# A pre-norm transformer layer on eight cores: transposes of h by DMA, a rotation three steps later, row sums from the writing instruction

**Profile.** The page is one execution under the profiler, slowest core; times in us unless marked ns, Lnnn a source line. Parts: engine busy times, 40 slices in busy tenths (PEclk is TensorE's granted clock), DMA queues, the critical chain, the costliest instruction groups (busy, mean ns, idle before and its releaser), DMA issues.

```text
span 1652.9 us, 46503 instructions; the slowest of 8 cores (1641.8 to 1652.9 us)
## 1 busy us (share of the span) xinstructions
PE 1571.6 (95%) x18031; PEld 613.8 (37%) x18031; DVE 883.3 (53%) x1448; ACT 1428.2 (86%) x1466; POOL 202.2 (12%) x280
## 2 busy tenths in 40 slices
PE   3879899999999999999999999989999999999999
PEld 2542243234224323322432333222224445445444
DVE  5855565654665665466466546512536753353353
ACT  5969899999999999998998999999996686676670
POOL 0240001000100100000000000003410212003200
PEclk9989999999999999999999999999999999999999
DMA  9734323332432433342233234254222588329923
GB/s 256 246 70 83 65 63 80 92 75 56 107 73 58 95 83 71 72 98 68 57 80 81 65 81 98 59 175 159 104 97 96 105 184 145 84 77 196 225 65 153
DMA packets 79317, 173.40 MB, mean 105 GB/s; under 512 B 9984, under 2 KB 33920, under 8 KB 78080
## 3 DMA queue, kind: packets, MB, share of 16 engines
q1 hardware_dynamic: 48960, 113.53, 21.0%
q0 software_dynamic: 30144, 56.90, 20.9%
HBM read 146.54 MB, written 33.03 MB: 109 GB/s over the span
## 4 chain that ended last, share of the span: by engine, by line
PE 80%; ACT 3%; DVE 3%; DVEq 2%; issue 2%; DMA 1%; SPq 1%; ACTq 0%
PE ps_m L1128 17%; PE ps_m L1145 17%; PE ps_x L300 17%; PE ps_m L950 10%; PE ps_m L980 10%; PE ps_m L1156 6%; ACT pp L1307 3%; DMA swb<-raw 1%; PE ps_m L996 1%; PE ps_x L840 1%; PE ps_x L295 1%; SPq L350 1%; DVEq L1417 1%; DVEq L374 0%; DVE raw L335 0%
## 5 line engine op out<-in xcount | busy, mean ns | idle before, releaser
L1307 ACT ACTIVATE pp<-ps_m,biasM 128x1024 bf16<-128x1024 f32 x1024 | 1095.1, 1118 | 36.8 <-PE ps_m L1131 34.4
L1128 PE MATMUL ps_m<-qb,kb 64*128 64x512 bf16 x1024 | 396.5, 387 | 15.3 <-ACT pp L1307 10.2
L1145 PE MATMUL ps_m<-pp,vb 128*32 128x512 bf16 x4096 | 399.2, 390 | 0.3 <-DVE oraw L1338 0.3
L1131 PE MATMUL ps_m<-qb,kb 64*128 64x512 bf16 x1024 | 398.0, 389 | 0.0
L1128 PEld LDWEIGHTS ps_m<-qb,kb 64*128 64x128 bf16 x1024 | 94.6, 92 | 391.8 <-issue 391.6
L300 PE MATMUL ps_x<-XT,wqk 128*32 128x512 bf16 x2688 | 219.2, 387 | 19.6 <-DVE raw L335 19.6
L1156 PE MATMUL ps_m<-pp,mats 128*32 128x512 bf16 x2048 | 200.4, 381 | 0.0
L1145 PEld LDWEIGHTS ps_m<-pp,vb 128*32 128x32 bf16 x4096 | 99.9, 93 | 219.4 <-issue 219.3
L950 PE MATMUL ps_m<-prep,vb 128*128 128x512 bf16 x768 | 171.0, 379 | 0.0
L335 DVE TENSOR_SCALAR raw<-ps_x,cols 128x512 bf16<-128x512 f32 x89 | 66.7, 749 | 154.9 <-PE ps_x L300 153.9
L1667 POOL DMA_DIRECT2D prep<-qwT_in x96 | 50.8, 530 | 771.2 <-DVE prep L1418 771.2
(11 more groups left out here) (153 smaller groups left out, 1724.9 us busy)
## 6 DMA issues: line engine op xcount, KB each, us to landing
prep<-sT_in SPq DMA_DIRECT2D x96, 256.0 KB
XT<-rows_in POOLq DMA_DIRECT2D x48, 512.0 KB, 9.1
xt<-x_in SPq DMA_DIRECT2D x32, 512.0 KB, 7.1
prep<-qwT_in POOLq DMA_DIRECT2D x96, 128.0 KB, 4.2
w_bf<-wout SPq DMA_DIRECT2D x48, 256.0 KB, 3.4
swb<-raw SPq DMA_DIRECT2D x168, 64.0 KB, 2.1
XT<-x_in SPq DMA_DIRECT2D x16, 512.0 KB, 6.3
x2scr<-XT SPq DMA_DIRECT2D x16, 512.0 KB, 2.9
```

Source lines behind the costliest of these rows:

```text
L1128: t.matmul(ps_s[:, o0:o0 + 512], kb[0:64, k0:k0 + 128], qb_[0:64, q0:q0 + 512], start=True, stop=True, tile_position=(0, 0))
L1131: t.matmul(ps_s[:, o0 + 512:o0 + 1024], kb[64:128, k0:k0 + 128], qb_[64:128, q0:q0 + 512], start=True, stop=True, tile_position=(64, 0)).t ...
L1145: t.matmul(ps_o[32 * i:32 * i + 32, :], vb[:, v0 + 32 * i:v0 + 32 * i + 32], pp[:, h0:h0 + 512], start=(kt == 0), stop=(kt == 31), tile_po ...
L1307: s.activation(pp[:, (j % NPB) * 1024:(j % NPB) * 1024 + 1024], ps_s[:, (j % 2) * 1024:(j % 2) * 1024 + 1024], AF.Exp, bias=biasM[:, p % 2 ...
```

**Starting point.**

| what | value |
|---|---|
| times of 3 runs, us | 1650.75, 1653.64, 1803.6 |
| profiled execution: its own time, its span | 1654.47 us, 1652.9 us (slowest core) |
| spans of the 8 cores | 1641.8 to 1652.9 us |
| busy: PE (TensorE) / its weight loads | 1571.6 us (95%) / 613.8 us (37%) |
| busy: ACT (ScalarE) | 1428.2 us (86%) |
| busy: DVE (VectorE) | 883.3 us (53%) |
| busy: POOL (GpSimd) | 202.2 us (12%) |
| chain that ended last | PE 80%, ACT 3%, DVE 3%, DVEq 2%, issue 2%, DMA 1%, SPq 1% |
| attention's exponential, L1307 ACT | 1024 times, 1095.1 us busy, 36.8 us idle before it |
| second stages, L950 PE, 768 matmuls | 171.0 us busy, 0.0 idle before them |
| first stages, L980 PE, 384 matmuls | 90.2 us busy by the records |

**Task.**

```python
h = x                                    # x: (4, 4096, 1024) float32
x = x + attn(layernorm(x))               # 16 heads of 64, rotary q and k, softmax, Wo, bias
h = layernorm(x)
for blk in range(3):
    y = qlora(h, 2 * blk)                # h @ dequant(q).T + bias + (h @ la.T) @ lb.T
    y = layernorm(y) * gamma + beta
    y = gelu(y)                          # exact
    h = qlora(y, 2 * blk + 1) + h
out = x + h                              # qlora: 1024 x 1024 weights, groups of 16 share a scale, LoRA rank 32
```

**Modification.** Three things. (1) For the second and third layer TensorE's transposes and ScalarE's evictions go; SyncE issues one transposing transfer for each 128 tokens, from the cast's buffer straight into hTt, and a cast waits for the transfer that read its buffer two casts before. (2) The row sum of a weight chunk, a reduction of 128x1024 of its own, is taken as accum_out by the two instructions that write the chunk, and the two halves are added in the step that scales by -1/D. Centering then stands right behind the sum, except for the use that ends at step 32, whose centering is at step 38. (3) VectorE's rotation of K group 3 starts at step 24 of the second block, not 21.

```diff
--- before.py
+++ after.py
@@ -788,6 +788,7 @@
                 h2_done = sem("h2_done")
                 hb2_done = sems("hb2_done", 4)
                 hb3_done = sems("hb3_done", 2)
+                hx_ld = sems("hx_ld", 2)
                 out_st = sems("out_st", 4)
 
 
@@ -844,8 +845,10 @@
 
                 def cast_h(s, k):
                     g = k % 16
-                    if k >= 2:
+                    if k < 18:
                         s.wait_ge(tp_done, k - 1)
+                    else:
+                        s.wait_ge(hx_ld[k % 2], 16 * ((k - 16) // 2))
                     s.activation(hb[:, (k % 2) * 1024:(k % 2) * 1024 + 1024],
                                  h[:, g * 1024:(g + 1) * 1024], AF.Identity).then_inc(hb_done, 1)
 
@@ -887,6 +890,16 @@
                                  ubank(k).rearrange("p (c t) -> p c t", c=NCH),
                                  AF.Identity).then_inc(hT_done, 1)
 
+                def h_turn(sy, k):
+
+                    g = k % 16
+                    sy.wait_ge(hb_done, k - 7)
+                    sy.dma_start_transpose(
+                        out=hTt[g // 4].rearrange("p (c t) -> p c t", c=NCH)[
+                            :, :, (g % 4) * 128:(g % 4) * 128 + 128],
+                        in_=hb[:, (k % 2) * 1024:(k % 2) * 1024 + 1024]
+                    ).then_inc(hx_ld[k % 2], 16)
+
                 def blocks_sy(sy):
                     for i in range(2, 6):
                         if i % 2 == 0:
@@ -894,6 +907,9 @@
                         else:
                             sy.wait_ge(y2_done, 32 * (i // 2))
                         sy.dma_start((wl0[:], wl1[:])[i % 2], w_bf[i]).then_inc(wl_ld[i % 2], 16)
+                        if i % 2 == 0:
+                            for g in range(16):
+                                h_turn(sy, 8 * i + g)
                     for g in range(16):
                         sy.wait_ge(h2_done, 32 + g + 1)
                         sy.dma_start(out_d[g * 128:(g + 1) * 128, :],
@@ -933,7 +949,7 @@
                                          accum_op=ALU.add).then_inc(hb2_done[n % 4], 16)
 
 
-                TP = ({k: 7 + k for k in range(1, 9)}, {1: 30, 2: 31}, {1: 46, 2: 47})
+                TP = ({k: 7 + k for k in range(1, 9)}, {}, {})
                 LAG = 3
 
                 def blocks_pe(t):
@@ -963,8 +979,11 @@
                             if k < 32:
                                 tb, o = k // 8, k % 8
                                 n = 32 * b + k
-                                if o == 0:
-                                    t.wait_ge(hT_done, 16 * b + 4 * (tb + 1))
+                                if o == 0 and b == 0:
+                                    t.wait_ge(hT_done, 4 * (tb + 1))
+                                elif o == 0:
+                                    for i in range(2):
+                                        t.wait_ge(hx_ld[i], 128 * (b - 1) + 32 * (tb + 1))
                                 if k == 2:
 
                                     if b == 0:
@@ -1004,8 +1023,6 @@
                             if g >= 3:
                                 t.wait_ge(h2_done, 16 * b + g - 2)
                             second(b, g)
-                            if g >= 2 and b < 2:
-                                transposes(t, 16 * (b + 1) + g - 2)
 
                 def blocks_act(s):
                     for b in range(3):
@@ -1044,8 +1061,6 @@
                             for g in range(16):
                                 s.wait_ge(h2_done, 16 * b + g + 1)
                                 cast_h(s, 16 * (b + 1) + g)
-                                if 1 <= g < 15:
-                                    evict_hT(s, 16 * (b + 1) + g - 1)
                                 if 1 <= g < 9:
                                     gelu(3, g - 1)
 
@@ -1325,7 +1340,7 @@
                         [row for row in PLAN[p - 1] if row[0] + row[1] == 128] if p > 0 else [])
 
                 ROPES = {(0, 18): ("K", 0, 0), (1, 2): ("K", 1, 1), (1, 12): ("K", 2, 2),
-                         (1, 21): ("K", 3, 3), (2, 10): ("Q", 0, 4), (2, 18): ("Q", 1, 5)}
+                         (1, 24): ("K", 3, 3), (2, 10): ("Q", 0, 4), (2, 18): ("Q", 1, 5)}
                 SQUARE = {0: 0, 1: 1, 2: 0, 3: 1, 4: 0, 5: 1}
 
                 def raw_group(p, kind, arg):
@@ -1442,7 +1457,8 @@
                             v.scalar_tensor_tensor(
                                 out=wh,
                                 in0=wh, scalar=1.0 / 7.5, in1=xbank(u), op0=ALU.mult,
-                                op1=ALU.add).then_inc(aux_free, 1)
+                                op1=ALU.add, accum_out=wsum[:, half:half + 1]
+                                ).then_inc(aux_free, 1)
 
                     def w_center(unit):
 
@@ -1451,13 +1467,12 @@
                             return
                         w0 = (ci % 2) * 1024
                         v.drain()
-                        v.reduce_sum(wsum[:, 0:1], Wf, axis=AX.X)
-                        v.drain()
-                        v.tensor_scalar(out=wsum[:, 1:2], in0=wsum[:, 0:1],
-                                        scalar1=-1.0 / D, scalar2=None, op0=ALU.mult)
+                        v.tensor_scalar(out=wsum[:, 2:3], in0=wsum[:, 0:1],
+                                        scalar1=wsum[:, 1:2], scalar2=-1.0 / D,
+                                        op0=ALU.add, op1=ALU.mult)
                         v.drain()
                         v.tensor_scalar(out=wout[:, w0:w0 + 1024], in0=Wf,
-                                        scalar1=wsum[:, 1:2], scalar2=None,
+                                        scalar1=wsum[:, 2:3], scalar2=None,
                                         op0=ALU.add).then_inc(w_done, 1)
 
                     rope_a(v, 0, "K", 3, 5)
@@ -1470,6 +1485,10 @@
                         for n in range(128):
                             kt, ended = dve_step(p, n)
                             j = p * 128 + n
+                            if n == 38:
+                                edge = use_at(p, 31)
+                                if edge is not None and edge[2] == "L":
+                                    w_center(edge[3])
                             if kt == 0 and j > 0:
                                 o_evict(blk_n)
                                 blk_n += 1
@@ -1485,7 +1504,7 @@
                                               raw_group(pq, kind, arg), xbank(u))
                                 elif kind == "L":
                                     w_sum(arg, u)
-                                    if kt != 0:
+                                    if n != 32:
                                         w_center(arg)
                                 elif kind == "NK0":
                                     norm_max(v, u, 0)
@@ -1526,10 +1545,6 @@
                             row = use_at(p, n)
                             if row is not None and row[2] == "L" and row[0] == n and kt < 31:
                                 w_scale(row[3])
-                            if kt == 10 and j >= 32:
-                                edge = use_at(p, n - 11) if n > 10 else use_at(p - 1, 127)
-                                if edge is not None and edge[2] == "L":
-                                    w_center(edge[3])
                             if p < 7 and (n // 32, kt) in ROPES:
                                 kind, g, i = ROPES[(n // 32, kt)]
                                 rope_a(v, p + 1, kind, g, 6 * (p + 1) + i)
@@ -1607,7 +1622,7 @@
                                 pq = p if n > 0 else p - 1
                                 if kind in ("K", "Q") and arg % 2 == 1:
                                     swap_dma(sy, raw_group(pq, kind, arg))
-                                elif kind == "L" and arg % 2 == 1 and kt != 0:
+                                elif kind == "L" and arg % 2 == 1 and n != 32:
                                     w_store(arg // 2)
                                 elif kind in ("F", "O") and arg % 2 == 1:
                                     x2_store(arg // 2)
@@ -1639,8 +1654,8 @@
                                 if blk_n < 28:
                                     o_store(blk_n)
                                 blk_n += 1
-                            if kt == 10 and j >= 32:
-                                edge = use_at(p, n - 11) if n > 10 else use_at(p - 1, 127)
+                            if n == 42:
+                                edge = use_at(p, 31)
                                 if edge is not None and edge[2] == "L" and edge[3] % 2 == 1:
                                     w_store(edge[3] // 2)
                             row = use_at(p, n)
```

**Effect.** Run time went up by 7.2%.

The changed kernel takes 1762 to 1788 us, and the ratio to the kernel before is 1.072 (95% interval 1.066 to 1.079). In some runs, of the kernel before too, the cores of one die show a lower granted clock and take longer (two of this kernel's, 1948 and 1992 us, with which the median of all is 1780.67 us), and comparisons leave these out. It is slower by 7%, where 1638 us was forecast. The profiled execution took 1762.18 us, with a span of 1760.6 us on its slowest core.

What follows compares the result with a forecast made beforehand. TensorE was taken to bound the feed-forward stages; 1653.6 us less 14.4 for transposes and 3 for attention gave 1636 us. The forecast was 1638 us, range 1628 to 1700.

Steps and rivals of the forecast that it cites:

- Taking TensorE's transposes away: Second feed-forward stage: 32 sets of transposes, about 0.45 us each, leave TensorE's path, saving 14.4 us.
- The attention change: Attention: shorter VectorE work and a moved rotation save an estimated 3 us of TensorE's 19.6 us wait for ps_x banks.
- A turn was expected to land in 4 to 6 us: Feed-forward: a transposing transfer of h, moving half an adding transfer's 512 KB, lands in 4 to 6 us.
- just inside: Feed-forward: cast (about 1 us) and landing together stay under the 6.9 us that two cast buffers allow.
- A lag of some groups costs nothing: Feed-forward: hTt is needed only in the next stage, so late transfers into it cost no time.
- The prediction's strongest way to a slower kernel: Feed-forward: transfers land in 12.1 us, one per 6.6 us, giving 1720 us; slower by over 2% had chance 0.34.

**Why the prediction was wrong.**

The kernel became 7% slower because the transposing transfers of h ("turns") ran on the same DMA engines as GpSimd's accumulating transfers ("adds"), and each kind made the other slow: a turn landed after 14.5 us in the median (up to 43.3 us) instead of 4.7 us with one eighth of the adds' bytes beside it, and an add after 18.2 instead of 9.3 us ahead of the third layer. ScalarE's casts, in order ahead of gelus and evictions, stood waiting for free buffers, and TensorE stood 145.7 us behind ScalarE. With the transposes and evictions of h back on TensorE and ScalarE and all else of the change kept, the kernel took 1623.9 us, so the whole loss comes with the turns, and the attention part gave 28 us back.

The feed-forward part, from its first matmul to the end, shows the shares as a ladder:

| second and third layer's h is | adds beside it | feed-forward part, us |
|---|---|---|
| transposed by TensorE (the kernel before, and the change with only the turns taken back) | full | 374.5 |
| transposed by DMA | one eighth of the bytes | 360.3 |
| copied by DMA, 2 KB pieces | full | 378.2 |
| copied by DMA, 256-byte pieces | full | 414.2 |
| transposed by DMA (the change) | full | 514.3 |

Point by point:

- Taking TensorE's transposes away was to save 0.45 us for each of 32 sets, 14.4 us. Right: with few adds beside the turns the part took 14.2 us less.
- The attention change was given 3 us of TensorE's 19.6 us of waiting for banks. Mis-sized: it brought 28 us, with the transposes given back to TensorE (1623.9 against 1651.8 us). Moving the rotation three steps later alone brought 19.1 us, and the sums in writing with the earlier centering the other 8.9 us. VectorE had stood 30.2 us, over 8 times, in its line for the transfer that swaps the rotation's halves, and with the move alone it stood 2.4 us. That wait belonged to another row (VectorE's swb, L366) than the one I took the term from. The gain matches the idle time of the exponentials more than TensorE's 19.6 us: 36.8 us before, 16.2 us with the move alone, 7.9 us with the whole attention change. This step alone would have missed the forecast to the other side: with few adds, where the turns landed in time, the kernel took 1609 us, below the range of 1628 to 1700.
- A turn was expected to land in 4 to 6 us, about half of the 9.3 us of an add with twice the bytes, and with the cast "just inside" the 6.9 us that two buffers allow. This is the step that failed. The number is right for a turn with little beside it (4.7 us) and was used for one beside queues that filled the DMA engines to 95.4%. Even a plain transfer of the same 256 KB in 2 KB pieces took 7.2 us there, and in 256-byte pieces 8.0 us with a tail to 19.3 us. Transposing took it to 14.5 us (11.8 us in the median ahead of the second layer, 24.1 us ahead of the third). So the bytes alone do not give the landing time.
- "A lag of some groups costs nothing", since hTt is needed only in the next stage. True of hTt, but the casts block ScalarE's line: TensorE's waits were for gelus (66.5 us) and for squares of evicted values (79.2 us), not for hTt.
- The prediction's strongest way to a slower kernel had the right chain (late landing, blocked casts, late gelus and evictions) and too small a price, 84 us for two layers from a landing of 12.1 us and one cast in 6.6 us. The casts came one in 5.8 us ahead of the second layer (16 casts start between 1321.0 and 1408.0 us) and one in 11.0 us ahead of the third (1475.8 to 1640.9 us). Ahead of the second layer GpSimd adds one transfer of 512 KB for each cast, ahead of the third up to two. TensorE's waits were 33.7 and 112.0 us.

Slower packets, not only more of them: in 30 us of the stretch with turns (1330 to 1360 us) a packet of a turn took 0.046 us beside the adds and 0.024 us with few; the adds' packet took 0.48 us beside turns, 0.31 us beside plain copies of as many pieces and 0.31 us before the change. The packets of both queues together took 127% of the engines' time there, so they overlapped and part of their length may be waiting; but 4.11 MB were moved, against 6.18 MB with plain copies. With four cast buffers instead of two a turn's packet took 0.091 us and the kernel 1800 us, so latency with too few in flight was not the limit. The Trainium skill says in "DMA: Bandwidth & Descriptors", section "Queues, rings and completion order", that each DMA engine goes round its queues packet by packet. Plain copies in 256-byte pieces beside the adds agree with it: both queues' packets together took 105% of the engines' time, and the adds' packets kept their 0.31 us. The longer and overlapping packets beside the transposing transfers are more than such alternation. In "Advanced Engine Details and Errata", section "X-Bar Transpose (TRN2)", the Trainium skill says that transposing DMAs are as fast as regular ones. Here that did not hold beside adding transfers: 8.0 us as a copy in the same pieces, 14.5 us transposed.

The rest, the 139.8 us by which the feed-forward part grew, plus the 14.2 us saved, less the 145.7 us of waits, is 8.3 us. It fits TensorE's clock after a stall: it was granted 0.50 of full speed, so 1.2 of 2.4 GHz, in a stretch in which TensorE had nothing to do (1600 to 1640 us), and the first group of 8 matmuls after that took 3.41 us, the second 2.48 us, where 1.73 us is usual. Over all four stalls the matmuls behind them took about 7.9 us longer than usual. The row of that stretch (us; PE, PEld, DVE, ACT, POOL busy; granted clock, DMA share, GB/s):

```profile
1600.00:1640.00 40.00, 0.00 (x0) 0.00 (x0) 0.00 (x0) 4.22 (x4) 6.15 (x7) 0.50 1.25 122
```

What stays open: which trait of the adding transfers lengthens the turns' packets, that they read and write the same place, or only that they come from another queue in packets of 3.6 KB. No run put large plain transfers of another queue beside the turns. SyncE's issues of the turns grew too, up to 14.65 us beside the adds where plain copies kept 0.6 us; whether that is part of the cause or follows from it was not tested. It was not tried either whether turns and adds kept apart in time (in the kernel before, 1420 to 1460 us had next to no DMA traffic) would keep the 14 us.

**What to carry to other kernels.**

Before work is moved from TensorE to DMA, read how full the DMA engines are in that very stretch, and take the landing time of the new transfers from a stretch as full. Then ask which engine's in-order line stands behind the transfer's buffer: a transfer that nobody needs soon still stops a whole engine when its source buffer is reused early. And where an engine stands in line for a transfer (VectorE for the swap here), starting that work a few steps later can be worth more than making instructions shorter (19.1 against 8.9 us here).

**What the runs showed of the hardware.**

- Transposing transfers from SBUF to SBUF and accumulating transfers slow each other: packets of 0.024 us (turns beside one eighth of the adds' bytes) and 0.31 us (adds without turns) were 0.046 and 0.48 us side by side. Plain transfers in equal pieces left the adding packets at 0.31 us.
- With little beside it, a transposing transfer of 256 KB (1024 packets) landed in 3.9 to 6.2 us, and SyncE was busy 1.2 us with issuing it in the median; a plain one in the same pieces kept SyncE 0.6 us. Beside the adds SyncE's longest single issue took 14.65 us:

```profile
L897 SPq DMA_TRANSPOSE kb<-swb x16: 1217/1532/14650, 1322.2 to 1553.6; - x16
```

- A reduction of 128x1024 took VectorE 1.22 us; taken as accum_out it cost a read of the accumulator of 0.083 us after each of the two writing instructions, which stayed at 0.688 us.
